# A vision layer's output projection weights are loaded and split in the first stage instead of the second

## What was changed

The eight pieces of `wo` join the list of the first stage, at windows 4k + 2, through its staging buffers; `aw` and `bm` move to 4k + 4. The second stage's loads, splits and waits for `wo` are taken out. On GpSimd the holds on low parts are taken out, and the window's addition now stands ahead of its table work.

```diff
--- before.py
+++ after.py
@@ -119,14 +119,14 @@
             "aw_hi": sbk("aw_hi", [P, KC, AW], f16), "aw_lo": sbk("aw_lo", [P, KC, AW], f16),
             "bm_hi": sbk("bm_hi", [P, D], f16), "bm_lo": sbk("bm_lo", [P, D], f16),
         }
-        s4_stage(nc, x, log_dt, lam, wq, wk, wv, aw, bm, br, consts, h0, W)
-        layer_stage(nc, wo, h0, out, W)
+        s4_stage(nc, x, log_dt, lam, wq, wk, wv, wo, aw, bm, br, consts, h0, W)
+        layer_stage(nc, h0, out, W)
...
 V_F, V_X, V_E, V_T, N_PRE = 15, 16, 17, 26, 49
 
 
-def s4_stage(nc, x, log_dt, lam, wq, wk, wv, aw, bm, br, consts, h0, W):
+def s4_stage(nc, x, log_dt, lam, wq, wk, wv, wo, aw, bm, br, consts, h0, W):
 
 
 
@@ -231,11 +231,10 @@
 
         PIECES = []
         for k in range(CHUNKS):
-            PIECES.append((4 * k + 1, "wq", k, D, 1))
+            PIECES += [(4 * k + 1, "wq", k, D, 1), (4 * k + 2, "wo", k, D, 1), (4 * k + 3, "wkv", k, 512, 2)]
             if k < 2:
-                PIECES.append((4 * k + 2, ("aw", "bm")[k], None, (KC * AW, D)[k], 1))
-            PIECES.append((4 * k + 3, "wkv", k, 512, 2))
-        SRC = {"wq": (wq,), "wkv": (wk, wv), "aw": (aw,), "bm": (bm,)}
+                PIECES.append((4 * k + 4, ("aw", "bm")[k], None, (KC * AW, D)[k], 1))
+        SRC = {"wq": (wq,), "wo": (wo,), "wkv": (wk, wv), "aw": (aw,), "bm": (bm,)}
 
         def loads_until(n):
             return 16 * sum(PIECES[i][4] for i in range(n % 2, n + 1, 2))
@@ -324,11 +323,9 @@
 
                 pool.wait_ge(pre_v, N_PRE)
                 for w in range(WINDOWS):
+                    add(w)
                     k, at = (w - 1) // PER_CHUNK, (w - 1) % PER_CHUNK
                     if w >= 1 and k + 1 < CHUNKS:
-                        lows = sum(piece[0] < w - 1 for piece in PIECES)
-                        if at in (0, 2, 3) and lows:
-                            pool.wait_ge(w_lo, lows)
                         if at == 0:
                             pool.wait_ge(tab_v, TV * k + 10)
                             first_angles(nc.gpsimd, k + 1).then_inc(tab_p, 1)
@@ -340,7 +337,6 @@
                             pool.wait_ge(tab_v, TV * (k + 1) + 7)
                             pool.wait_ge(tab_p, TP * (k + 1) + 2)
                             digits_m1(nc.gpsimd, k + 1).then_inc(tab_p, 1)
-                    add(w)
 
             @block.scalar
             def _(act):
...
@@ -766,17 +760,9 @@
                     reached(sp, xl_done[0], 2, b)
                     sp.dma_start(h_ln[:, :], row(h0, b)).then_inc(ln_in, 16)
 
-                def load_wo(k):
-                    n = k % len(wo_at)
-                    if k >= len(wo_at):
-                        sp.wait_ge(wo_lo, n + 1)
-                    sp.dma_start(wo_at[n][:, :], wo[k * P:k * P + P, :]).then_inc(wo_in[n], 16)
-
                 def load_res(b):
                     if not has(b):
                         return
-                    if b == 0:
-                        sp.wait_ge(wo_lo, KC)
                     reached(sp, h1_done, 2, b)
                     sp.dma_start(h_res[:, :], row(h0, b)).then_inc(res_in, 16)
 
@@ -851,14 +837,7 @@
                     p_transpose(i, 7)
 
 
-                body(-3, 1)
-                for k in range(len(wo_at)):
-                    load_wo(k)
-                body(-2, 0)
-                for k in range(len(wo_at), KC):
-                    load_wo(k)
-                for i in range(-1, NB + 3):
-                    body(i, i % 2)
+                bodies(sp, body)
                 sp.wait_ge(out_sent, 16 * NB)
 
             @block.tensor
...
@@ -1056,15 +1033,9 @@
                     reached(act, ln_v[w], 8, b, 8)
                     if w:
                         reached(act, xl_done[1], 2, b)
-                    if w and b == 0:
-                        act.wait_ge(wo_lo, KC)
                     dst, src = (xn, h1[odd]) if w else (h_ln, h_ln)
                     A.activation(dst[:, :], src[:, :], ACT.Identity, bias=nrm[w][:, 6:7],
                                  scale=nrm[w][:, 5:6]).then_inc(ln_x[w], 1)
-
-                def weight_high(k):
-                    act.wait_ge(wo_in[k % len(wo_at)], 16 * (k // len(wo_at) + 1))
-                    A.activation(W["wo_hi"][:, k, :], wo_at[k % len(wo_at)][:, :], ACT.Copy, scale=WS).then_inc(wo_hi, 1)
 
                 def x_high(w, b):
                     if not has(b):
...
@@ -1225,11 +1188,6 @@
                     norm_half(0, h_ln, b, 0)
                     norm_half(0, h_ln, b, 1)
                     norm_stats(0, b)
-
-                def weight_low(k):
-                    dve.wait_ge(wo_hi, k + 1)
-                    V.scalar_tensor_tensor(W["wo_lo"][:, k, :], wo_at[k % len(wo_at)][:, :], WS, W["wo_hi"][:, k, :],
-                                           ALU.mult, ALU.subtract).then_inc(wo_lo, 1)
 
                 def x_low(w, b, half):
                     if not has(b):
@@ -1379,15 +1337,7 @@
                     q_double(i + 1, 1)
 
 
-                body(-3, 1)
-                body(-2, 0)
-                for k in range(len(wo_at)):
-                    weight_low(k)
-                body(-1, 1)
-                for k in range(len(wo_at), KC):
-                    weight_low(k)
-                for i in range(NB + 3):
-                    body(i, i % 2)
+                bodies(dve, body)
 
             @block.gpsimd
             def _(pool):
```

More of the change, by code:

```diff
@@ L616, in _, with layer_stage @@
                             last.then_inc(tok_done, 1)
-def layer_stage(nc, wo, h0, out, W):
+def layer_stage(nc, h0, out, W):
     with ExitStack() as ctx:
@@ L673, in layer_stage @@
         h2 = sb("h2", [P, D])
-        wo_at = (h2, h1[0], h1[1], xn, h_res)
         s_ps = [ps(f"s_ps{i}") for i in range(2)]
         pv_ps, pa, pb, pc, pd, tx = (ps(n) for n in ("pv_ps", "pa", "pb", "pc", "pd", "tx"))
-        wo_in = [sem(f"wo_in{i}") for i in range(len(wo_at))]
-        wo_hi = sem("wo_hi")
-        wo_lo = sem("wo_lo")
         ln_in = sem("ln_in")
@@ L929, in wo_half @@
                         return
-                    if k0 == 0 and b == 0:
-                        pe.wait_ge(wo_lo, KC)
                     if k0 == 0 and half == 0:
@@ L1157, in _ @@
                 A.preload_act_table_set("natural_log_exp_and_others")
-                body(-3, 1)
-                body(-2, 0)
-                for k in range(len(wo_at)):
-                    weight_high(k)
-                body(-1, 1)
-                for k in range(len(wo_at), KC):
-                    weight_high(k)
-                for i in range(NB + 3):
-                    body(i, i % 2)
+                bodies(act, body)
             @block.vector
```

## The program it belongs to

```python
def reference(x, ...):
    h = _L0_tok_ref(log_dt, Lambda, x, 1024)          # 64 blocks of 128 tokens x 1024
    h = h + _L0_attn_ref(_layernorm(h), Wq, Wk, Wv, Wo)
    h = h + _L0_ffn_ref(_layernorm(h), A, B, Wr, br)
    return h

def _L0_tok_ref(log_dt, Lambda, W, L):
    ...
    P = dt_Lambda[..., None] * pos - P_max[..., None]
    K = jnp.einsum('chn,hnl->chl', Wc, jnp.exp(P))
    return K.real

def _L0_attn_ref(x, Wq, Wk, Wv, Wo):
    # 32 query heads, 8 key and value heads of 32, rotary positions, causal softmax
    ...
    ctx = jnp.einsum('bhqk,bhkd->bhqd', attn, v_h)
    return ctx.transpose(0, 2, 1, 3).reshape(b, t, D_OUT) @ Wo
```

## Where the time went without the edit

| | before |
|---|---|
| median of 3 runs | 2468.72 us (2460.68 to 2469.83) |
| the profiled execution's own time | 2468.72 us |
| its span | 2466.9 us |
| PE busy | 2328.3 us (94%) |
| VectorE (DVE) busy | 1944.7 us (79%) |
| ScalarE (ACT) busy | 1846.5 us (75%) |
| GpSimd (POOL) busy | 1651.9 us (67%) |
| chain that ended last | PE 67%, DVE 15%, issue 3%, ACT 2% |
| load of h_ln, 512 KB, x64, issue to landing | 4.3 us (median) |
| the second stage's first load issued | 257.93 us |

### Profiler output for the unedited kernel

How to read it: one execution, slowest core, us unless ns; L and a number is a source line. 1 busy time by engine, 2 the same in 40 slices (tenths; PEclk the granted TensorE clock), 3 DMA queues, 4 the chain that set the end, 5 groups by cost and what they waited for, 6 DMA issues and landing times.

```text
span 2466.9 us, 58945 instructions
## 1 busy us (share of the span) xinstructions
PE 2328.3 (94%) x18704; PEld 1227.7 (50%) x18704; DVE 1944.7 (79%) x7924; ACT 1846.5 (75%) x6398; POOL 1651.9 (67%) x1529
## 2 busy tenths in 40 slices
PE   3998589999999999999999999999999999999986
PEld 2786234445555454455544455554544545454443
DVE  8989468788877888887778888778888877888864
ACT  5887367777777777777777777777777777777773
POOL 1544177777777777777777777777777777777772
PEclk9999789999999999999999999999999999999997
DMA  2877579999999999999999999999999999999984
GB/s 73 251 224 227 165 135 168 185 184 186 186 185 176 182 186 184 187 185 185 174 184 186 182 185 188 184 175 182 186 184 186 188 182 175 183 186 185 184 164 98
DMA packets 1199526, 443.65 MB, mean 180 GB/s; under 512 B 1149552, under 2 KB 1151856, under 8 KB 1199216
## 3 DMA queue, kind: packets, MB, share of 16 engines
q1 hardware_dynamic: 1199216, 439.89, 89.9%
HBM read 87.42 MB, written 67.11 MB: 63 GB/s over the span
## 4 chain that ended last, share of the span: by engine, by line
PE 67%; DVE 15%; issue 3%; ACT 2%; DMA 1%; POOL 1%; SPq 0%; ACTq 0%; POOLq 0%; DVEq 0%
PE pb L870 8%; PE pb L872 7%; PE pb L871 7%; PE pa L870 6%; PE pa L871 6%; PE pa L872 6%; PE pv_ps L899 4%; PE pc L870 4%; PE pc L872 4%; PE pc L871 4%; PE s_ps L884 4%; DVE pr L1180 2%; DVE bn L1199 2%; DVE h L1295 2%; DVE nrm L1213 2%
## 5 line engine op out<-in xcount | busy, mean ns | idle before, releaser
L1023 ACT ACTIVATE pr<-pr,smin 128x128 f32<-128x128 f32 x2048 | 792.9, 389 | 109.0 <-DVE smin L1180 108.6
L1407 POOL TENSOR_TENSOR p<-pr,p 128x512 f16<-128x512 f32 x512 | 600.5, 1173 | 255.5 <-ACT p L1033 245.4
L1399 POOL TENSOR_TENSOR pr<-pr,rinv 128x512 f32<-128x512 f32 x512 | 529.4, 1039 | 272.3 <-DVE rinv L1188 272.3
L1033 ACT ACTIVATE p<-pr 128x512 f16<-128x512 f32 x512 | 319.6, 624 | 239.9 <-POOL pr L1399 219.9
L1180 DVE CUSTOM_DVE_ANT_0 pr<-s_ps,cst 128x128 f32<-128x128 f32 x2048 | 471.9, 285 | 27.8 <-POOL p L1407 15.8
L1023 ACT ACTIVATION_READ_ACCUMULATOR pr<-pr,smin 128x1 f32 x2048 | 383.8, 187 | 0.0
L612 PE MATMUL hps<-z,xw 128*128 128x256 f32 x848 | 190.8, 386 | 61.2 <-POOL xw L322 42.2
L884 PEld LDWEIGHTS s_ps<-kt,qt 128*128 128x128 f16 x2048 | 152.5, 98 | 148.4 <-DVE smin L1180 48.6
L870 PE MATMUL pa<-wkv_hi,xt 128*128 128x512 f16 x512 | 197.5, 386 | 28.1 <-DMA xt<-xs 28.1
L1239 DVE TENSOR_TENSOR xs<-h_ln,xs 128x512 f16<-128x512 f32 x128 | 123.6, 967 | 125.0 <-ACT xs L1074 125.0
L884 PE MATMUL s_ps<-kt,qt 128*128 128x128 f16 x2048 | 200.2, 221 | 19.3 <-DVE smin L1180 12.7
(11 more groups left out here) (196 smaller groups left out, 5646.3 us busy)
## 6 DMA issues: line engine op xcount, KB each, us to landing
h<-hout SPq DMA_DIRECT2D x128, 256.0 KB, 3.8
h_ln<-h SPq DMA_DIRECT2D x64, 512.0 KB, 4.3
h_res<-h SPq DMA_DIRECT2D x64, 512.0 KB, 4.8
out<-h SPq DMA_DIRECT2D x64, 512.0 KB, 5.5
pt<-p SPq DMA_TRANSPOSE x512, 3.3
xa<-x SPq DMA_DIRECT2D x16, 256.0 KB, 4.2
xb<-x SPq DMA_DIRECT2D x32, 128.0 KB, 3.9
wst<-wq SPq DMA_DIRECT2D x8, 512.0 KB, 5.6
```

Source lines behind the costliest of these rows:

```text
L1023: last = A.activation(p, p, ACT.Exp, bias=smin[g % 2][:, j:j + 1], scale=-1.0, accum_out=rsum[g % 2][:, j:j + 1])
L1033: A.activation(p16[g % 2][:, 0:HG * P], pr[g % 2][:, :], ACT.Copy).then_inc(ph_done, 1)
L1399: nc.gpsimd.tensor_tensor(p3, p3, rinv[g % 2][:, :].unsqueeze(2).broadcast_to([P, HG, P]), ALU.mult).then_inc(p_norm, 1)
L1407: nc.gpsimd.tensor_tensor(p[:, HG * P:], pr[g % 2][:, :], p[:, 0:HG * P], ALU.subtract).then_inc(pl_done, 1)
```

## Forecast, written ahead of the run

The prediction took VectorE to set the pace, with TensorE nearly full too. From 2468.7 us it added 14 us in the first stage and took off 5 us in the second: about 2477 us, range 2463 to 2493.

## Timing with the edit

New time over old: 1.0057, so slower.

The changed kernel takes 2479.39 us, median of six runs (2478.73 to 2480.55), against 2465.24 us, median of six runs of the kernel before (2460.68 to 2469.83). The ratio is 1.0057, with a 95% interval of 1.0047 to 1.0067: slower by about 14 us. The profiled execution of before was at the upper end of its spread, 3.5 us above the median, so the two traces differ by less: 2478.4 against 2466.9 us.

A forecast was written before the change was run, and what follows sets the result against it.

The forecast's parts named there:

- eight times 1.2 plus seven times 1.4: First stage: added wo_lo splits on VectorE in eight periods plus new theta waits in seven, summed to 19.6 us before absorption.
- 6.08 less 4.3: Second stage: first load of h_ln, with five wo loads behind it, against a median load; counted as 1.6 us.
- That VectorE would wait for theta: First stage: GpSimd makes theta only after the window's addition, giving VectorE 1.4 us of new wait in each of seven periods.
- What waits absorb: First stage: waits of 0.9 us and more at the other splits shrink, absorbing 5 us of the added 19.6 us.
- The moved splits in the first stage: First stage: one wo_lo of 1.22 us on VectorE and one wo_hi on ScalarE added in each of eight periods.
- The way to the other side that the forecast named: Waits at splits absorb nearly all new VectorE work, and a calmer DMA queue gives 6 to 8 us at the transition: 2462 us.
- The second stage gives 5 us back: Second stage's start: eight splits removed, the last three in the chain with 3.40 us, plus 1.6 us for h_ln's first load.
- That taking the holds off gives nothing back: First stage, GpSimd: removing its holds gains nothing, since its addition already starts right behind VectorE's part.

## Review

### Why the prediction was right, and where it was not

The forecast was 2477 us, 8 us more than before, in a range of 2463 to 2493. The measured time is 2479.4 us, 14.2 us more than 2465.2. The time lies in the range and the direction was right, but one cause was missed and two terms were mis-sized. That 2477 came so near is in part luck: the three runs from which the forecast started put the kernel before at 2468.7 us, 3.5 us above the median of six, so the added time was nearly twice the 8 us forecast. The measured 0.57% lies in the class "slower by over 0.5%", which had a chance of 0.40, and not in the one within 0.5%, which had 0.51. Two small slips in its sums do not matter: eight times 1.2 plus seven times 1.4 is 19.4 (19.6 only with 1.22), and 6.08 less 4.3 is nearly 1.8, where it counted 1.6.

**The main cause is the order on GpSimd, not the moved splits.** With `wo` moved into the first stage and GpSimd's schedule kept as before, the kernel took 2467.1 us, 2.8 us above the kernel before in the same runs (2464.3), a ratio of 1.0012. With GpSimd's new schedule as well it is 14.2 us above (1.0057), 11.4 us more. With GpSimd's new schedule alone, and `wo` left in the second stage, it took 2473.8 us, a ratio of 1.0047. With `wo` moved and the holds off, but the addition last, it took 2465.1 us, a ratio of 1.0007. So it is the addition standing first that costs.

**That VectorE would wait for theta: right.** The forecast was that GpSimd, done with the addition first, would make theta too late, 1.4 us in each of seven periods, 9.8 us. The trace of the changed kernel shows 11.2 us in seven, 1.3 us each but for one of 3.5 us. With the addition first in that window alone, and last in all others, the kernel took 2471.2 us, a ratio of 1.0035 where the addition last everywhere gave 1.0007. But not all of that is the wait: in that kernel GpSimd's table products also met VectorE's splits, which took 5.2 us longer in all, against 1.1 us with the addition last. So the wait is shown as forecast; what it alone does to the time is not.

**What the forecast left out: GpSimd's table products now run beside VectorE's.** Its sum had only the wait for theta as the price of the new order. But the addition first also shifts two GpSimd products by one addition (2.37 us), from beside VectorE's `pi`, whose second input lies in PSUM, to beside VectorE's own table products, whose inputs both lie in SBUF. Those rose from 0.69 to 1.64 and from 0.68 to 1.53 us, 12.6 us over seven periods. Each ended 0.55 us behind GpSimd's, which had begun first. With the addition first in those two windows of four alone, and no wait for theta, the kernel took 2474.8 us, a ratio of 1.0045 against 1.0007. The Trainium skill, SBUF — State Buffer, section "SBUF: two separate sides", says that VectorE and GpSimd share a pair of ports under "an exclusive lock, not a bandwidth split", and that a VectorE operation with two SBUF inputs blocks against a GpSimd operation that reads SBUF. This case's trace agrees: ends 0.55 us apart in both pairs, and 1.21 us unchanged for `pi`, with one input in PSUM.

**What waits absorb: too small.** The forecast let 5 us of the added work vanish in waits at the other splits. VectorE's waits for ScalarE's high parts fell from 17.0 to 6.9 us, 10.1 us. The first stage's account, from the traces: 9.8 us for eight low splits (8 x 1.22), 11.2 us for theta, 12.6 us for the products, less 10.1 us of waits, less 1.1 us because the first angle step no longer meets the addition (0.61 to 0.43 us, six times), is 22.4 us. Two more of VectorE's instructions had been held in the kernel before, once each, and are not held now: 2.45 against 0.43 us for a second angle step, and 1.28 against 0.61 us for a table step. That takes off 2.7 us, to 19.7 us. The measured lengthening is 18.8 us against 14 forecast; the 0.9 us left were not placed. The missed 12.6 us and the waits that took up 5 us more than forecast cancel in part, which also brought the forecast near.

**The moved splits in the first stage: right in kind.** VectorE set the pace there, yet the eight splits moved alone left the time at a ratio of 1.0012. In that kernel the waits at splits fell from 17.0 to 12.8 us, and the first stage grew by 5.1 us in the trace (257.93 to 263.06) for 9.8 us of added VectorE work. The way to the other side that the forecast named, waits absorbing nearly all of the new work and a time of 2462 us, did not come: they took up 4.2 of 9.8 us.

**The second stage gives 5 us back: too much.** The forecast took 3.4 us for three low splits in the chain and 1.6 us for a first load of `h_ln` that had `wo` loads behind it. The splits did stand in the chain, with 3.4 us, in both kernels that kept them there. But that load took 3.55 us with the same `wo` loads behind it when only GpSimd's schedule was changed, and 5.05 us in the changed kernel with none, so its 6.08 us cannot be put down to them. The rest of the execution was 7.3 us shorter in the trace after than before, yet 6.1 us shorter too where `wo` stayed in the second stage and only GpSimd's schedule was changed (2202.9 against 2209.0 us). So the trace of before was long there for another reason, not found, and the 7.3 us cannot be taken as the gain of the move. The two traces that differ by the move alone, both with GpSimd's new order, differ by 1.2 us in the rest (2202.9 and 2201.7): of the 3.4 us for the splits, 1.5 us were lost again in the longer first load. From the times, the move as a whole costs 2.8 us with the old order (2467.1 against 2464.3) and some 4.7 us with the new one (14.2 us above before against 9.5, with ratios whose intervals overlap): what the second stage gave back did not pay for the first.

**That taking the holds off gives nothing back: not contradicted.** With `wo` moved and the addition last, the kernel took 2465.1 us without the holds and 2467.1 us with them, with ratios whose intervals overlap.

Open is how much of the 11.4 us each of the two new costs carries. Over the addition last everywhere, the ratio rises by 0.0028 with the addition first in the window of theta (with the 4 us of longer splits that came with it), by 0.0038 with it first in the two windows of the table products, and by 0.0050 with it first in all.

### What to carry to other kernels

Moving work onto a full engine costs less than its busy time where that engine also waits (here 2.8 us net for 9.8 us of splits, with what the other stage gave back), and the waits that will shrink can be read in the table of waits beforehand. A change of order on an engine that idles half the time is not free: list, for each of its instructions, what it will newly run beside on VectorE and who waits for its result. Where a VectorE operation must overlap GpSimd's work, prefer one with an input in PSUM: `pi` and `z` kept their times here. An experiment that moves one instruction back can make a new meeting elsewhere, so read all the durations of its trace before calling its cost a single one.

### What the runs showed of the hardware

- Where an operation of VectorE that reads and writes SBUF alone overlapped one of GpSimd, the one that had begun second ended its own duration, less about 0.14 us, after the first. VectorE behind GpSimd: 0.69 us became 1.64 us, and `wo_lo`, 1.22 us alone, took 1.72 us beside one of 1.05 us that had begun 0.41 us earlier. GpSimd behind VectorE: its product of 1.28 us took 1.94 us beside `wq_lo`, which had begun 0.41 us earlier and kept its 1.21 us.
- An operation of VectorE with one tensor as input, in SBUF, was held too: TENSOR_SCALAR, 0.43 us alone, took 2.45 us beside an addition of 2.40 us that had begun 0.23 us earlier.
- A `z` product of two VectorE instructions, 2.35 us, with one input in PSUM, kept its time beside GpSimd's addition of 2.36 us.
- The first load of 512 KB behind the first stage took 3.1 to 6.1 us in the eight traces. With `wo` loads queued behind it, it took 6.08 and 3.55 us, without them 3.11 to 5.05 us; what sets its time was not found.
